# Weight preparation of two attention layers issued inside the first attention's program block

**Profile.** One profiled execution on the slowest core, in us unless ns is written; L12 is line 12 of the kernel. 1 busy time (PEld: TensorE's weight loads), 2 busy tenths in 40 slices (PEclk: granted clock), 3 DMA queues, 4 the chain that ended last, 5 costly groups with the idle time before them and its releaser, 6 DMA issues.

```text
span 1822.3 us, 42953 instructions
## 1 busy us (share of the span) xinstructions
PE 1454.9 (80%) x12951; PEld 677.3 (37%) x12951; DVE 1274.9 (70%) x2488; ACT 1125.1 (62%) x1745; POOL 784.9 (43%) x1596
## 2 busy tenths in 40 slices
PE   0257777777777774268999999999999999999996
PEld 0135445444444453122333333333333333333332
DVE  4147666766677653247888888888888888888882
ACT  0126555555555543216877787777777777878775
POOL 2337666667666643111443343334333433442321
PEclk9769999999999986568999999999999999999999
DMA  4335545555554531021223122222322232222121
GB/s 123 96 99 154 168 159 167 169 174 164 166 178 152 177 115 60 12 72 53 83 68 94 56 72 91 78 72 67 96 78 72 67 96 63 86 68 90 49 63 35
DMA packets 173750, 182.36 MB, mean 100 GB/s; under 512 B 21184, under 2 KB 165480, under 8 KB 173680
## 3 DMA queue, kind: packets, MB, share of 16 engines
q1 hardware_dynamic: 170608, 173.07, 30.6%
q0 software_dynamic: 3072, 8.39, 1.6%
HBM read 96.20 MB, written 83.89 MB: 99 GB/s over the span
## 4 chain that ended last, share of the span: by engine, by line
PE 43%; ACT 7%; issue 4%; DVE 3%; POOL 1%; DMA 1%; SPq 0%; ACTq 0%; DVEq 0%; POOLq 0%
PE ctxp L552 12%; PE sc L487 11%; ACT prob L669 6%; PE bankB L628 4%; PE mx L497 3%; PE bankB L611 3%; PE bankA L639 2%; PE bankA L611 1%; PE bankT L611 1%; PE bankA L628 1%; DVE mf L735 1%; PE bankT L639 1%; ACT ctxT L693 1%; PE bankB L639 1%; DVE part_k L761 1%
## 5 line engine op out<-in xcount | busy, mean ns | idle before, releaser
L669 ACT ACTIVATE prob<-sc,unfit_f 128x512 f32<-128x512 f32 x1024 | 654.8, 686 | 209.1 <-PE sc L487 205.2
L735 DVE TENSOR_REDUCE mf<-mx 128x1 f32<-128x512 f32 x1024 | 668.4, 684 | 127.5 <-PE mx L497 121.3
L487 PE MATMUL sc<-qstack,kstack 58*128 58x512 f16 x1024 | 353.3, 388 | 28.6 <-ACT prob L669 17.5
L497 PE MATMUL mx<-kstack,qstack 56*128 56x512 f16 x1024 | 363.3, 395 | 4.8 <-DVE mf L735 4.8
L552 PE MATMUL ctxp<-prob,vp 128*32 128x512 f32 x2048 | 276.4, 612 | 1.5 <-ACT prob L669 1.2
L669 ACT ACTIVATE prob<-sc,unfit_a 128x512 f32<-128x512 f32 x256 | 172.0, 689 | 121.7 <-PE sc L489 121.5
L487 PEld LDWEIGHTS sc<-qstack,kstack 58*128 58x128 f16 x1024 | 81.0, 93 | 362.3 <-ACT prob L669 271.6
L879 POOL TENSOR_SCALAR msmall<-mf 128x16 f32<-128x16 f32 x128 | 34.5, 270 | 365.3 <-DVE mf L735 276.3
L737 DVE TENSOR_REDUCE mf<-mx 128x4 f32<-128x512 f32 x256 | 168.1, 678 | 13.7 <-PE mx L499 13.6
L890 POOL CAST ctxh<-ctxn 128x256 f16<-128x256 f32 x128 | 51.3, 401 | 209.0 <-DVE ctxn L754 207.6
L489 PE MATMUL sc<-qstack,kstack 58*128 58x128 f16 x1024 | 99.2, 224 | 29.7 <-DVE mf L737 12.4
(11 more groups left out here) (258 smaller groups left out, 2395.2 us busy)
## 6 DMA issues: line engine op xcount, KB each, us to landing
kstack<-k_stack SPq DMA_DIRECT2D x256, 96.0 KB, 2.3
qstack<-q_stack SPq DMA_DIRECT2D x256, 96.0 KB, 2.3
q_stack<-part_q SPq DMA_DIRECT2D x64, 256.0 KB, 2.2
k_stack<-part_k SPq DMA_DIRECT2D x64, 256.0 KB, 2.4
res<-h_rows SPq DMA_DIRECT2D x32, 512.0 KB, 4.0
pe_t<-in_c_pe SPq DMA_DIRECT2D x16, 512.0 KB, 5.4
h_rows<-emb_t SPq DMA_DIRECT2D x16, 512.0 KB, 2.9
q_stack<-part_q SPq DMA_DIRECT2D x64, 128.0 KB, 2.1
```

The source lines that it names most:

```text
L487: return mm(to[:], kstack[rows, g, jj, t * P:(t + 1) * P], qstack[rows, g, jj, :], start=True, stop=True)
L497: return mm(to[:], qstack[rows, g, jj, t * P:(t + 1) * P], kstack[rows, g, jj, :], start=True, stop=True)
L669: nc.scalar.activation(prob[:, at, :], sc[k % 2][:], ACT.Exp, scale=unfit[fam][:, 0:1]).then_inc(s["exp_done"], 1)
L735: ins = nc.vector.tensor_reduce(to[:, t, j:j + 1], mx[k % 2][:], AX.X, ALU.max, negate=True)
```

**Timings so far.**

| what | value |
|---|---|
| time, median of 3 runs | 1828.6 us (1827.69 to 1832.99) |
| profiled execution, its own time | 1824.1 us |
| its span | 1822.3 us |
| PE busy | 1454.9 us (80%) |
| DVE busy | 1274.9 us (70%) |
| ACT busy | 1125.1 us (62%) |
| POOL busy | 784.9 us (43%) |

**Computes.**

```python
h = emb[x] + pe                                        # x: 16 x 512 token numbers; width 256, 16 heads of 16
# first attention, on layernorm(h): at each of the 512 positions the 16 batch rows attend to one another
Vu = V + Bm @ A
W = m / (norm(Vu) + 1e-08) * Vu                        # for q and v; k and out are plain
out = softmax(q @ k.T * scale) @ v @ out_w.T + out_b
h = h + out
# second attention: over the 512 tokens of a batch row
pooled = hidden_states.mean(axis=1)                    # hidden_states = layernorm(h); each batch row attends over its 512 tokens
hid = relu(pooled @ gw1.T + gb1)
logits = hid @ gw2.T + gb2
top_vals, top_idx = top_k(logits, 2)
gates = softmax(top_vals)
q = x @ Wm.T + sum_k gates[k] * U[idx[k]] @ (S * V[idx[k]] @ x) + b      # k, v and out likewise
h = h + out
```

**Change tried.**

`setup` and `gating` are no longer blocks of their own. Each returns handlers for tokens that the attentions' prologues now hold, and these run inside the attention's block. In the first prologue `sl`, `sk`, `sa`, `sd`, `sb`, `sm` and `sn` are the old setup, placed beside the embedding of item 0; `sq` waits until a weight's float16 parts are written, one weight at a time. `sf`, `sg` and `sh` take the norms and the scale factors of the second attention's weights, which `gating` did before. The squares of the two low-rank weights go from VectorE to ScalarE. The second prologue keeps `gm` (weights scaled on ScalarE, mask rows cleared on GpSimd, on VectorE before) and `g` (the gates). Both prologues have a new order: in the first the maxima of item 0 are taken before item 1's statistics and projections, and item 1's embedding is loaded earlier; in the second the three expert scalings of item 0 are issued together, `wv` comes behind the projections, and item 1's transposes and expert products are put between the maxima of item 0. `NPROB`, the number of buffers for exponentials, goes from 8 to 16, with its wait moved accordingly, and a projection now waits for its operands' copies also where they used the same PSUM bank. The loads of the gates' own weights go into the first attention as well.

```diff
-NPROB = 8
+NPROB = 16
...
+    def first_prologue(self):
+
+        rows_of = lambda m: [(x, m, 0) for x in ("pns",)] + self.roots(m - 2) + [(x, m, 0) for x in ("pna", "xs")]
+        out = [("prep", 0, 0), ("sl", 0, 0), ("sk", 0, 0), ("pg", 0, 0), ("sk", 0, 1), ("sa", 0, 0), ("pa", 0, 0), ("ps", 0, 0)]
+        out += [("pns", 0, 0)] + self.roots(-2) + [("sd", 0, 0), ("pna", 0, 0), ("xs", 0, 0), ("sb", 0, 0), ("sm", 0, 0), ("prep", 1, 0)]
+        out += [("sn", 0, 0), ("pg", 1, 0), ("t0", 0, 0), ("t1", 0, 0), ("sq", 0, 0), ("q0", 0, 0), ("sq", 0, 1), ("k0", 0, 0), ("sw", 0, 0)]
+        out += [("q1", 0, 0), ("k1", 0, 0), ("sw", 0, 1), ("sr", 0, 0), ("sr", 0, 1), ("sq", 0, 2), ("v0", 0, 0), ("v1", 0, 0)]
+        out += [("vc", 0, 0), ("vc", 0, 1), ("vc", 0, 2), ("sr", 0, 2), ("pa", 1, 0), ("ps", 1, 0), ("sf", 0, 0), ("sz", 0, 0)]
+        out += [tok for g in range(2) for tok in [("M", 0, (g, k)) for k in range(self.blocks)] + [("mh", 0, g)]] + [("m", 0, 0), ("md", 0, 0)]
+        out += rows_of(1) + [("t0", 1, 0), ("t1", 1, 0), ("q0", 1, 0), ("k0", 1, 0), ("sw", 1, 0), ("prep", 2, 0), ("pg", 2, 0), ("pa", 2, 0)]
+        return in_two(out + [("sg", 0, 0), ("sh", 0, 0)])
+
+    def second_prologue(self):
+
+        out = [("prep", 0, 0), ("gm", 0, 0), ("g", 0, 0), ("t0", 0, 0), ("t1", 0, 0)] + [(f"u{a}", 0, 0) for a in "qkv"]
+        out += [("wq", 0, 0), ("wk", 0, 0), ("wsq", 0, 0), ("wsk", 0, 0), ("q0", 0, 0), ("k0", 0, 0), ("sw", 0, 0), ("q1", 0, 0), ("k1", 0, 0)]
+        out += [("sw", 0, 1), ("sr", 0, 0), ("sr", 0, 1), ("prep", 1, 0), ("wv", 0, 0), ("wsv", 0, 0), ("v0", 0, 0), ("v1", 0, 0)]
+        out += [("vc", 0, 0), ("vc", 0, 1), ("vc", 0, 2), ("sr", 0, 2), ("uq", 1, 0), ("uk", 1, 0), ("gz", 0, 0)]
+        out += [("M", 0, (0, k)) for k in range(self.blocks)] + [("mh", 0, 0)]
+        out += [("M", 0, (1, k)) for k in range(4)] + [("t0", 1, 0)] + [("M", 0, (1, k)) for k in range(4, 8)] + [("t1", 1, 0), ("m", 0, 0), ("md", 0, 0)]
+        out += [("M", 0, (1, k)) for k in range(8, 12)] + [("wq", 1, 0)] + [("M", 0, (1, k)) for k in range(12, 16)] + [("mh", 0, 1), ("wk", 1, 0)]
+        return in_two(out + [("wsq", 1, 0), ("wsk", 1, 0)])
+
     def prologue(self):
 
-        prepare = lambda m: ([(x, m, 0) for x in ("prep", "pg", "pa", "ps", "pns")] + self.roots(m - 2)
-                             + [(x, m, 0) for x in ("pna", "xs", "t0", "t1")]
-                             + [(x + a, m, 0) for a in "qkv"[:3 - m] for x in ("u", "w", "ws") if self.second])
-        half = lambda m, c: [(f"q{c}", m, 0), (f"k{c}", m, 0), ("sw", m, c)]
-        out = prepare(0) + half(0, 0) + half(0, 1) + [("sr", 0, 0), ("sr", 0, 1), ("v0", 0, 0), ("v1", 0, 0)]
-        out += [("vc", 0, 0), ("vc", 0, 1), ("vc", 0, 2), ("sr", 0, 2)] + prepare(1)
-        if not self.second:
-            out += half(1, 0) + [("prep", 2, 0), ("pg", 2, 0), ("pa", 2, 0)]
-        out += [tok for g in range(2) for tok in [("M", 0, (g, k)) for k in range(self.blocks)] + [("mh", 0, g)]]
-        return in_two(out) + [("m", 0, 0), ("md", 0, 0)]
+        return self.second_prologue() if self.second else self.first_prologue()
...
+        def on_sync(sp):
+            def first_loads(m, value, _):
                 with nc.allow_non_contiguous_dma(reason="a few hundred bytes of biases"):
                     for to, of in loads:
                         sp.dma_start(to, of).then_inc(s_w, 16)
...
+            def later_loads(m, value, _):
+                with nc.allow_non_contiguous_dma(reason="a few hundred bytes of biases"):
                     for to, of in later:
                         sp.dma_start(to, of).then_inc(s_late, 16)
...
+
+            return dict(sl=first_loads, sm=mask_rows, sn=later_loads)
+
+        def on_gpsimd(pool):
+            def fill(m, value, i):
+                nc.gpsimd.memset(kstack[HALF * i + 32:HALF * i + HALF], FAR).then_inc(s_fill, 1)
+                pool.wait_ge(s_fill, i + 1)
+                if i:
+                    pool.wait_ge(s_w, all_loads)
+
+            return dict(sk=fill)
+
...
+            def constants(m, value, _):
...
+                dve.wait_ge(s_w, all_loads)
...
+            def directions(m, value, _):
+                dve.wait_ge(s_pe, 1)
...
+                    v.tensor_tensor(W[a][:].rearrange("p c o -> p (c o)"), sc[i][:], W[a][:].rearrange("p c o -> p (c o)"), ALU.add).then_inc(s_added, 1)
+            def weights(m, value, _):
+                dve.wait_ge(s_sums, 1)
+                dve.wait_ge(s_added, 2)
...
+            def bounds(m, value, _):
+                dve.wait_ge(s_late, all_later)
+                dve.wait_ge(s_norms, 15)
+                link(v.tensor_tensor(bound[:, 1], part_sum[:, :, 0], part_sum[:, :, 1], ALU.mult))
+                link(v.tensor_tensor(bound[:, 0], sall[:], sall[:], ALU.mult))
+                link(v.tensor_tensor(bound[:, 0], bound[:, 0], bound[:, 1], ALU.mult))
+                link(v.scalar_tensor_tensor(out=bound[:, 0], in0=bound[:, 0], scalar=float(RANK), in1=part_sum[:, :, 2], op0=ALU.mult, op1=ALU.add))
+                v.tensor_copy(bound[:, 1], part_sum[:, :, 3]).then_inc(s_bound, 1)
+
+            def fits(m, value, _):
+                dve.wait_ge(s_bounds, 1)
+                v.tensor_copy(all_sum[:].rearrange("p s a -> p (s a)"), ctxp[:, 0:8]).then_inc(s_read, 1)
+                dve.wait_ge(s_read, 1)
+                link(v.scalar_tensor_tensor(out=size2[:, 0], in0=all_sum[:, 0], scalar=2.0 * D, in1=all_sum[:, 1], op0=ALU.mult, op1=ALU.add))
+                link(v.tensor_scalar(size2[:, 0], size2[:, 0], 1e-30, None, ALU.add))
+                for step in rsqrt_steps(v, all_sum[:, 0], size2[:, 0], size2[:, 1], size2[:, 2]):
+                    link(step())
+                for step in fit_steps("f", all_sum[:, 0], size2[:, 1, 0:2]):
+                    link(step())
+                v.tensor_tensor(sall[:], sall[:], fit["f"][:], ALU.mult).then_inc(s_fitted, 1)
+
+            return dict(sa=constants, sd=directions, sb=weights, sg=bounds, sh=fits)
...
+            def direction_squares(m, value, _):
+                for i, a in enumerate("qv"):
+                    act.wait_ge(s_added, i + 1)
+                    act.wait_ge(s_square, 5 + i)
+                    nc.scalar.activation(spare[:], W[a][:].rearrange("p c o -> p (c o)"), ACT.Square, accum_out=ssum[:, i:i + 1]).then_inc(s_square, 1)
+            def norms(m, value, _):
+                act.wait_ge(s_late, all_later)
+                act.wait_ge(s_square, 7)
...
+            def weights(m, value, i):
+                act.wait_ge(s_parts, i + 1)
...
+            def stacks(m, value, _):
+                pe.wait_ge(s_rows, 64)
+                pe.wait_ge(s_fill, 2)
+                pe.wait_ge(s_parts, 4)
+
+            def bounds(m, value, _):
+                pe.wait_ge(s_bound, 1)
+                nc.tensor.matmul(ctxp[:, 0:8], ones[:], bound[:].rearrange("p s a -> p (s a)"), start=True, stop=True).then_inc(s_bounds, 1)
+                pe.wait_ge(s_read, 1)
+
+            return dict(sa=directions, sb=sums, sq=weights, sz=stacks, sg=bounds)
+
+        return dict(PE=on_tensor, DVE=on_vector, ACT=on_scalar, POOL=on_gpsimd, SP=on_sync)
...
+            def gates(m, value, _):
+                dve.wait_ge(s_fitted, 1)
+                dve.wait_ge(s_p, 1)
+                link(v.tensor_copy(pooledT[:].rearrange("p c b -> p (c b)"), mx[0][:, 0:KC * BATCH]))
...
+                dve.wait_ge(s_p, 5)
+                for i in range(4):
+                    v.tensor_scalar(coef[:, :, i], mx[1][:, 0:BATCH], sall[:, i:i + 1], None, ALU.mult).then_inc(s_coef, 1)
+                dve.wait_ge(s_main, 7)
...
+            def scaled(m, value, _):
+                act.wait_ge(s_fitted, 1)
+                for i, a in enumerate("qkvo"):
+                    if a in biases:
+                        nc.scalar.activation(biases[a][:], biases[a][:], ACT.Copy, scale=fit["f"][:, i:i + 1]).then_inc(s_main, 1)
+                    nc.scalar.activation(main[a][:], main[a][:], ACT.Copy, scale=fit["f"][:, i:i + 1]).then_inc(s_main, 1)
+                act.wait_ge(s_main, 7)
+
...
+            def clear(m, value, _):
+                for b in (0, HALF):
+                    nc.gpsimd.memset(qstack[b:b + NMASK], 0.0).then_inc(s_zero, 1)
+                pool.wait_ge(s_zero, 2)
+
+            def gates(m, value, _):
+                pool.wait_ge(s_coef, 4)
+
+            return dict(gm=clear, g=gates)
...
                     for x in operands:
-                        if ph.bank_of[x] != ph.bank_of[kind]:
-                            pe.wait_ge(free[ph.bank_of[x]], value(use(x)))
+                        pe.wait_ge(free[ph.bank_of[x]], value(use(x)))
...
                     if k % 4 == 0 and (not isinstance(m, int) or block_no(m) >= NPROB):
-                        act.wait_ge(s["pv_done"], value(lambda m: block_no(m) // 4 - 1))
```

(103 more changed lines are left out.)

231 lines of the change are left out of this document (101 added, 130 removed).

**Predicted.** Chains of waits on nearly idle engines, with no engine full, were taken to set the time at both ends of the change; 1828.6 - 37 - 43 is 1748.6 us, plus 2 us of added TensorE waits: 1750 us, range 1736 to 1769 us.

**Effect.** The edit saved 4.0% of the run time.

| | time, median | lowest to highest | runs |
|---|---|---|---|
| before | 1828.1 us | 1827.4 to 1833.0 | 4 |
| changed | 1758.8 us | 1753.2 to 1760.7 | 4 |

The ratio is 0.9604 (95% interval 0.9588 to 0.9621): faster by 69 us. The profiled execution of the changed kernel took 1759.96 us, its span is 1758.2 us, 64.1 us less than the span before (the profiled execution before, 1824.1 us, was 4 us under the median of its kernel).

What follows compares the result with a forecast made beforehand.

Steps and rivals of the forecast that it cites:

- The start: Start of the kernel: first projection at about 31 us, third group's maxima at about 90 us, a gain of 37 us.
- Between the attentions: Between the two attentions: first projection 31 us earlier, first scores at about 785 us, a gain of 43 us.
- The loops: Middle rows of each attention: nothing expected there; 2 us in all for added waits on TensorE.
- The case that the forecast named against itself: Inside the attentions: doubled buffer and added waits cost 3 us per row, 32 rows, ending at 1845 us; slower 0.02.

**Why the prediction was right, and which term was too small.**

**Main cause.** The change made the kernel faster, from 1828.1 to 1758.8 us, because at two places nearly idle engines stood in a chain of waits, and each place became about 40 us shorter: the start by 37.0 us, the stretch between the two attentions by 40.9 us. Two separate things did it, and over the whole kernel they add. Folding the weight preparation into the attentions' blocks, with the old order of the prologues and the old loops, took 1788.3 us (40 us gained). The new order of the prologues, with setup and gating left as blocks of their own, took 1795.7 us (32 us gained). Together that is 72 us; with both and the old loops the kernel took 1753.6 us, 75 us gained.

**The start, right.** The forecast put the first projection at 31 us, the second row's at 66 us and the third group's maxima at 90 us, a gain of 37 us. The profile has them at 31.9, 65.6 and 90.7 us, before they were at 55.4, 95.3 and 127.7 us: 37.0 us. The reasoning held too. The weight chain on VectorE became what the projection waits for (4.56 us, released by the write of `wh_q`), and it moved back by only 4.3 us, with the statistics now ahead of it and the loads shared; ahead of the third group's maxima VectorE waited for the third row's gather. What the forecast did not see is that 1.8 of the 4.3 us are one small VectorE instruction that was held while GpSimd worked (see the end of this text). The rest of the gain came from the order: folded but in the old order, the first projection stood at 32.1 us and the third group's maxima at 107.4 us.

**Between the attentions, right to 2 us.** The forecast was a gain of 31 us for the first projection and of 43 us for the first score of the second attention, 18 us of them because the gates no longer stand behind the squares and the scale factors. From the last pooled sum of the first attention the first step of the gates fell from 21.7 to 4.0 us (17.6 us), the projection from 49.0 to 19.1 us (30 us) and the score from 105.3 to 64.4 us (41 us). Folding alone brought the score to 83.6 us, the order alone to 82.4 us: 22 and 23 us. The 2 us that are missing are covered by one instruction of the gates on VectorE: it took 2.86 us, 0.28 us before, and stands in the chain of waits. GpSimd was clearing the mask rows at that time, work that the change had moved there from VectorE.

**The loops, the term that was too small.** The forecast gave 2 us in all to the waits added in the loops, and said of the rows in the middle of each attention that they would not change. In the profiled run the first attention's rows took 612.0 us where they had taken 595.2 us. That is 16.8 us, against a gain of 3.0 us in the second attention, and it is why the profiled span fell by 64.1 us and not by the 77.9 us of the two ends. The two medians are 69 us apart: the profiled execution of the kernel before was 4 us faster than its median, so the 16.8 us overstate the usual loss. Four things are in it:

- The wait for operand copies that had used the same PSUM bank is redundant in order, but not free. It stands ahead of the output projection, where TensorE has just been waiting for `ctxT`; the idle time there is 0.77 us in all five kernels without it and 0.96 us in all three with it. An item (512 tokens) gets 0.2 us longer in the first attention (37.5 to 37.7 us in the kernel before, 37.6 to 37.8 in the changed one with 8 buffers) and 0.08 us in the second: about 4 us over 32 items. The case that the forecast named against itself, 3 us per item, is far off. Put alone into the kernel before, this edit cost 7.7 us (ratio 1.0034, 1.0020 to 1.0049). Taken out of the changed kernel it gave back 9.6 us, from 1758.8 to 1749.2 us; taken out of the changed kernel with 8 buffers, nothing (1753.4 and 1753.6 us). The mean of the three is 5.7 us; the executions of one kernel scatter by more (1750.5 to 1761.8 us with 8 buffers).
- The clock. An item during which TensorE was granted 1.2 GHz for a short while took up to 39.4 us, with a granted clock of 0.96, against 37.8 us at 1.00. The profiled run of the changed kernel had eight such items of twelve, that of before one. In a slow item TensorE waited for `ctxh` (0.94 us) and then for `ctxT` (0.95 us), and the output projection behind them took 2.72 us in place of 1.47 us; but the same waits stand in items where the clock held. The Trainium skill, "TensorE: Matmul & The Clock Gate", part 1, says that a hardware block sets the clock by how busy the engine has been of late. Between the attentions the traces agree: from the last pooled sum to the first projection TensorE was busy for 10.4 of 49.0 us before, at a granted clock of 0.50, and for 6.4 of 19.1 us in the changed kernel, at 0.59. Why it falls in one item of the loop and not in the next, no run here shows. Every kernel had at least one such item, and the four times of the changed kernel go with the clock: 1753.2 us at 0.952, 1757.7 at 0.948, 1760.0 at 0.946, 1760.7 at 0.945.
- Folding itself: 0.1 us per item in the first attention, in all kernels that have it, with the same lists in the loop and 8 buffers too, and 0.1 us less per item in the second where the added waits are left out. What does this was not found.
- Scatter of the profiles. With the new order alone, whose loop is the one of before, the same rows took 602.3 us, and with folding, order and the old loop 598.9 us: 7.1 and 3.7 us more than before, from neither of the two loop edits. And in the second attention the two kernels with the new order, folding and the added waits took 991.1 us, all others 994.1 to 996.4 us, with TensorE busy for 930 us in place of 934 to 936 us on the same instructions. With 8 buffers the waits thus go with 4.6 us more in the first attention and 4.3 us less in the second, which fits the unchanged whole time. One profile each; whether the waits do the second part, or chance, is not shown.

**What stays open.** That the longer wait raises the number of slow items (8 and 4 in the changed kernels with it, 2 in both without) is suggested by one profile each; in the kernel before it brought 2 where another kernel without it had 2 as well. An expectation that undisturbed items would return to 37.5 us, and the whole to 1744 to 1749 us, once both loop edits were undone failed (37.6 us, 1753.6 us). The doubling of the buffers for exponentials made no difference that could be measured (1753.4 us with 8, 1758.8 us with 16, overlapping).

**The total.** 1750 us was forecast, 1758.8 us measured. Of the 9 us between, 2 us are the stretch between the attentions. The rest lies in the loops, whose added waits were put at 2 us. Undoing both loop edits gave back 5 us (1753.6 us), undoing the waits alone 10 us (1749.2 us); what the waits cost is no better known than that, since folding and the scatter of the clock move the same rows by some us.

**What to carry to other kernels.**

Where all engines are thin, follow one chain and move each mark: what releases it now, and what will once the present releaser is gone. Hiding a preparation and reordering what comes behind it were worth about the same here (40 and 32 us), and neither did the other's work. Look also at what runs beside a chain on another engine: the clearing of the mask rows, moved from VectorE to GpSimd, ran while a gate instruction of VectorE on the chain was held for 2.6 us. A wait that can never be the last one still costs where its engine has just been released by another wait, and in a loop this is paid in each round; leave out what the order already implies.

**What the runs showed that was not expected.**

- A small VectorE instruction can be held for as long as GpSimd works beside it. One of the gates (16x8 elements) took 2.86 us in each of the five kernels whose gates run inside the second attention's block, and its twin directly behind it 0.28 us. In each of the five, GpSimd was clearing the mask rows, two instructions of 3.50 us, and the long instruction ended 0.02 us behind the second of them (713.28 and 713.26 us in the changed kernel). A cast of the gates, 0.16 us before, took 0.62 us and ended in the same way behind the first (709.72 and 709.70 us). At the start, a VectorE instruction on 128x6 elements took 2.01 us in place of 0.17 us in the same five kernels and ended 0.02 to 0.03 us behind the split of the normalised rows on GpSimd (25.43 and 25.41 us). In the three kernels with setup and gating as blocks of their own GpSimd was idle at these times, and all three ran at their short times. Other VectorE instructions ran beside the clearing unhindered (0.15 us), so it does not hit every kind. No run with the clearing moved elsewhere was made; by these rows it would give back up to 2.6 us, an estimate.
- In the first attention's loop the clock falls for short stretches in some items and not in others, with the same waits ahead; such an item of the changed kernel took 38.9 to 39.4 us in place of 37.9 us.
- The folded kernels without the added waits run an item of the second attention in 61.75 us instead of 61.84 us, though its loop is the same.
